# A selective scan whose input product stays in the PSUM banks of B

### What does this kernel compute?

```python
dA = jnp.einsum('bld,dn->bldn', delta, A)
dB_u = jnp.einsum('bld,bld,bln->bldn', delta, u, Bm)
...
dA_cumsum = jnp.exp(jnp.cumsum(shifted[:, ::-1], axis=1))[:, ::-1]
xs = jnp.cumsum(dB_u * dA_cumsum, axis=1) / (dA_cumsum + 1e-12)
y = jnp.einsum('bldn,bln->bld', xs, Cm)
return y + u * D
```

### What does the change do?

The product is written over B in `psB`, and the scan reads it there and writes `xs`. On VectorE the order of a step becomes q, product, scan; the waits for z and for x_end move with the first writes of q and xs. On TensorE `spread` is split: C of step N + 1 is spread after q of step N, B of N + 1 after the scan of N (`x_done`; `NBUF` = 2 is the count it starts with), at the end of the iteration. z is added up two steps later instead of one, and the side work's places on TensorE move from -5 to -1.

```diff
@@ -897,22 +897,22 @@
                 dve.wait_ge(s["du_ready"], i * 2 + 2)
                 for n in range(DST):
                     N, p, px = i * DST + n, n % NBUF, n % NX
-                    dve.wait_ge(s["B_ready"], N + 1)
-                    dve.wait_ge(s["z_done"], N + 1)
-                    dve.wait_ge(s["x_kept"], N + 1)
-                    dve.tensor_tensor(xs[:, px, :].rearrange("p (e l) -> p e l", l=GRID),
-                                      psB.rearrange("p b (e l) -> p (b e) l", l=GRID), head(du[:, ip, :]), ALU.mult)\
-                        .then_inc(s["dBu_done"], 1)
-                    side_work_at(3 * n, 0, work, i, ip, pre, post)
                     dve.wait_ge(s["m_ready"], N + 1)
                     dve.wait_ge(s["C_ready"], N + 1)
+                    dve.wait_ge(s["z_done"], N + 1)
                     dve.scalar_tensor_tensor(q[:, px, :], m[:, p, :], 1.0, psC.rearrange("p b c -> p (b c)"),
                                              ALU.add, ALU.mult).then_inc(s["q_done"], 1)
+                    side_work_at(3 * n, 0, work, i, ip, pre, post)
+                    dve.wait_ge(s["B_ready"], N + 1)
+                    dBu = psB.rearrange("p b (e l) -> p (b e) l", l=GRID)
+                    dve.tensor_tensor(dBu, dBu, head(du[:, ip, :]), ALU.mult).then_inc(s["dBu_done"], 1)
                     side_work_at(3 * n + 1, 0, work, i, ip, pre, post)
                     dve.wait_ge(s["a_ready"], N + 1)
+                    dve.wait_ge(s["x_kept"], N + 1)
                     dve.wait_ge(s["dBu_done"], N + 1)
-                    dve.tensor_tensor_scan(xs[:, px, :], a[:, p, :, :].rearrange("p e l -> p (e l)"), xs[:, px, :], 0.0,
-                                           ALU.mult, ALU.add).then_inc(s["x_done"], 1)
+                    dve.tensor_tensor_scan(xs[:, px, :], a[:, p, :, :].rearrange("p e l -> p (e l)"),
+                                           psB.rearrange("p b c -> p (b c)"), 0.0, ALU.mult, ALU.add)\
+                        .then_inc(s["x_done"], 1)
                     side_work_at(3 * n + 2, 0, work, i, ip, pre, post)
 
             side_work_alone(PRE, work, 0, 0)
@@ -1198,18 +1198,21 @@
             work |= dict(turn=turn, tail_B=tail_B, tail_C=tail_C, proj=proj, idft=idft, logits=logits,
                          out_turn=out_turn)
 
-            def spread(N, n, p):
+            def spread_C(N, n, p):
 
                 g, r = n // GR, n % GR
-                if not isinstance(N, int) or N >= 1:
-                    pe.wait_ge(s["dBu_done"], N)
-                for c in range(2):
-                    last = mm(psB[:, c, :], sel[:, r, :], head(stack[:, p, g, :])[:, c * HI:(c + 1) * HI, :])
-                last.then_inc(s["B_ready"], 1)
                 pe.wait_ge(s["q_done"], N + NBUF)
                 for c in range(2):
                     last = mm(psC[:, c, :], sel[:, GR + r, :], head(stack[:, p, g, :])[:, c * HI:(c + 1) * HI, :])
                 last.then_inc(s["C_ready"], 1)
+
+            def spread_B(N, n, p):
+
+                g, r = n // GR, n % GR
+                pe.wait_ge(s["x_done"], N + NBUF)
+                for c in range(2):
+                    last = mm(psB[:, c, :], sel[:, r, :], head(stack[:, p, g, :])[:, c * HI:(c + 1) * HI, :])
+                last.then_inc(s["B_ready"], 1)
 
             def add_up(N, p, c):
 
@@ -1222,28 +1225,26 @@
             def iteration(i, ip, pre, post):
                 N0 = i * DST
                 pe.wait_ge(s["bc_low"], (i + 1) * NR)
-                for n in range(2):
-                    spread(N0 + n, n, ip)
-                if post:
-                    for n in (2, 1):
-                        for c in range(2):
-                            add_up(N0 - n, (DST - n) % NX, c)
+                spread_C(N0, 0, ip)
+                spread_B(N0, 0, ip)
                 for n in range(DST):
-                    if n + 2 < DST:
-                        spread(N0 + n + 2, n + 2, ip)
-                    if n == 0:
+                    if n + 1 < DST:
+                        spread_C(N0 + n + 1, n + 1, ip)
+                    if n == 2:
 
                         if post:
                             pe.wait_ge(s["yg_ready"], i)
                         for c in range(2):
                             mm(psY[:, c, :], diagD[:, :], head(u[:, :])[:, c * HI:(c + 1) * HI, :], stop=False)
-                    side_work_at(3 * n, -5, work, i, ip, pre, post)
-                    if 1 <= n < DST - 1:
-                        add_up(N0 + n - 1, (n - 1) % NX, 0)
-                    side_work_at(3 * n + 1, -5, work, i, ip, pre, post)
-                    if 1 <= n < DST - 1:
-                        add_up(N0 + n - 1, (n - 1) % NX, 1)
-                    side_work_at(3 * n + 2, -5, work, i, ip, pre, post)
+                    side_work_at(3 * n, -1, work, i, ip, pre, post)
+                    if n >= 2 or post:
+                        add_up(N0 + n - 2, (DST + n - 2) % NX, 0)
+                    side_work_at(3 * n + 1, -1, work, i, ip, pre, post)
+                    if n >= 2 or post:
+                        add_up(N0 + n - 2, (DST + n - 2) % NX, 1)
+                    side_work_at(3 * n + 2, -1, work, i, ip, pre, post)
+                    if n + 1 < DST:
+                        spread_B(N0 + n + 1, n + 1, ip)
 
             side_work_alone(PRE, work, 0, 0)
             iterations(pe, iteration)
```

### What did one profiled run look like?

One profiled execution on the slowest core, in us unless ns is written; L12 is line 12 of the kernel. 1 busy time (PEld: TensorE's weight loads), 2 busy tenths in 40 slices (PEclk: granted clock), 3 DMA queues, 4 the chain that ended last, 5 costly groups with the idle time before them and its releaser, 6 DMA issues.

```text
span 2616.4 us, 22383 instructions
## 1 busy us (share of the span) xinstructions
PE 1910.8 (73%) x7084; PEld 847.4 (32%) x7084; DVE 2256.6 (86%) x1652; ACT 1492.2 (57%) x1950; POOL 1345.5 (51%) x614
## 2 busy tenths in 40 slices
PE   4576777687776787777876876868777678778764
PEld 2232223242332423333332422324233242224242
DVE  2599999999899988999999898898889998999812
ACT  3584547566475655655565654856547565457513
POOL 0558554943467434763549435484346843554310
PEclk9598888897898887888888878879779888889865
DMA  1000000000000000000000000000000000000000
GB/s 68 17 0 1 0 1 17 0 1 1 21 1 0 1 6 17 0 1 1 5 16 1 1 0 6 17 1 1 1 5 1 0 1 5 1 0 1 5 1 4
DMA packets 17397, 14.44 MB, mean 6 GB/s; under 512 B 8816, under 2 KB 17008, under 8 KB 17136
## 3 DMA queue, kind: packets, MB, share of 16 engines
q1 hardware_dynamic: 17264, 12.84, 1.6%
HBM read 10.71 MB, written 2.13 MB: 5 GB/s over the span
## 4 chain that ended last, share of the span: by engine, by line
DVE 36%; issue 29%; PE 19%; ACT 10%; POOL 5%; DVEq 1%; DMA 0%; POOLq 0%; SPq 0%; ACTq 0%
PE ps L925 19%; DVE xs L914 16%; DVE xs L903 8%; DVE q L909 3%; ACT a L632 2%; POOL z L428 2%; POOL room L379 2%; DVE room L703 1%; DVE room L778 1%; ACT m L636 1%; ACT L459 1%; ACT ln_r L461 1%; ACT room L539 1%; DVE room L861 1%; DVE room L871 1%
## 5 line engine op out<-in xcount | busy, mean ns | idle before, releaser
L428 POOL TENSOR_TENSOR z<-q,xs 128x1024 f32<-128x1024 f32 x384 | 944.8, 2461 | 966.5 <-DVE xs L914 799.4
L914 DVE TENSOR_TENSOR_SCAN xs<-a,xs 128x1024 f32<-128x1024 f32 x384 | 1047.3, 2727 | 0.2
L925 PE MATMUL ps<-z,half_ident 128*128 128x512 f32 x1536 | 897.6, 703 | 13.2 <-POOL z L428 13.2
L925 PE MATMUL ps<-stack,sel 96*128 96x512 bf16 (+1 forms) x2304 | 526.6, 354 | 299.3 <-DVE xs L903 207.9
L903 DVE TENSOR_TENSOR xs<-ps,du 128x1024 f32<-128x1024 f32 x384 | 462.5, 1204 | 86.8 <-PE ps L925 81.0
L636 ACT ACTIVATE m<-dsum,eps_col,Ahalf 128x1024 f32<-128x1024 f32 x384 | 472.2, 1230 | 0.6
L909 DVE SCALAR_TENSOR_TENSOR q<-m,ps 128x1024 f32<-128x1024 f32 x384 | 463.4, 1207 | 0.3
L632 ACT ACTIVATE a<-delta,Aneg 128x1008 f32<-128x1008 f32 x384 | 430.6, 1121 | 0.1
L925 PEld LDWEIGHTS ps<-z,half_ident 128*128 128x128 f32 x1536 | 326.2, 222 | 282.4 <-issue 221.1
L615 ACT ACTIVATE x_end<-xs 128x16 f32<-128x16 f32 x384 | 86.1, 224 | 562.9 <-DVE xs L914 562.3
L925 PEld LDWEIGHTS ps<-stack,sel 96*128 96x128 bf16 x2304 | 150.3, 103 | 717.2 <-DVE xs L903 349.0
(11 more groups left out here) (152 smaller groups left out, 1528.8 us busy)
## 6 DMA issues: line engine op xcount, KB each, us to landing
xin<-x_dram SPq DMA_DIRECT2D x16, 512.0 KB, 4.5
out_dram<-outT SPq DMA_DIRECT2D x16, 130.0 KB
pack<-packed_dram SPq DMA_DIRECT2D x1, 1276.5 KB, 6.0
room<-packed_dram SPq DMA_DIRECT2D x1, 992.0 KB, 7.9
```

What stands on the lines that cost most here:

```text
L428: pool.tensor_tensor(z[:, p, :], q[:, p, :], xs[:, p, :], ALU.mult).then_inc(s["z_done"], 1)
L914: dve.tensor_tensor_scan(xs[:, px, :], a[:, p, :, :].rearrange("p e l -> p (e l)"), xs[:, px, :], 0.0, ALU.mult, ALU.add).then_inc(s["x_do ...
L925: return pe.matmul(o, lhsT, rhs, start=start, stop=stop, skip_group_check=True)
```

### What were the times without the change?

| | before |
|---|---|
| measured time, median of 3 | 2616.75 us |
| profiled execution: its own time is its span | 2616.4 us |
| VectorE (DVE) busy | 2256.6 us (86%) |
| TensorE (PE) busy | 1910.8 us (73%) |
| ScalarE (ACT) busy | 1492.2 us (57%) |
| GpSimd (POOL) busy | 1345.5 us (51%) |
| mean granted TensorE clock | 0.831 of full speed |
| chain that ended last, largest shares | DVE 36%, issue 29%, PE 19%, ACT 10%, POOL 5% |

### Did it help?

Slower: a run takes 2.4% more time than it did.

The kernel after the change took 2687.03 us (median of 4 runs, 2683.51 to 2691.57), beside it the kernel before 2617.73 us: a ratio of 1.0241, 95% interval 1.0199 to 1.0284. The forecast was 2500 us.

What follows compares the result with a forecast made beforehand. The prediction took VectorE to bound the kernel in the scan steps, busy 2256.6 of 2616.4 us. Its sum was 2617 - 200 (scan) + 80 (late B), about 2500 us, range 2410 to 2610.

Steps and rivals of the forecast that it cites:

- 200 us off the scan: VectorE's scan: with one PSUM operand, 0.5 us less in each of 384 steps, 200 us, all on the path.
- the scan queues with GpSimd: Scan on VectorE and z on GpSimd exclude each other, both reading two SBUF operands; one scan lasted 7.69 us.
- the free scan for about 2.2 us: Scan on VectorE without queueing: about 2.2 us instead of 2.73 on average.
- a spread by itself fits under q: TensorE's spread of B, started only after the scan ends, is hidden by q alone, 1.2 us.
- 0.71 us for an average pair: Average time claimed for a pair of spread matmuls on TensorE, against 0.61 us for one behind its release.
- 55 waits: Late arrivals from TensorE before the change: 55 waits that cost 81 us.
- I allow 80 us more: Allowance for late B, now behind adds and side work in TensorE's program order: 80 us added.
- The strongest rival that the forecast named: TensorE's in-order chain bounds: further 0.6 us per step, 230 us lost, near 2730 us; slower by over 0.2%: 0.11.

### Why was the prediction wrong?

The forecast took 200 us off the scan, added 80 us for steps in which B comes late, and so came to 2500 us; the kernel took 2687.03 us, against 2617.73 us before.

The main cause of the loss: TensorE lost its lead. Before the change its program had the spreads of B and C two steps ahead of the side work and the adds, and a late B had q and the scan of the step before to hide it. Afterwards one pair of PSUM banks holds B from its spread to the end of the scan, and TensorE's program spreads C behind q and B at the end of the same iteration, behind the side work and the adds. Whatever delays TensorE in a step by more than q hides then reaches VectorE in that step. The product's idle time rose from 86.8 to 248.8 us, nearly all of it in 140 of the 384 steps. Neither engine is full (VectorE 78%, TensorE 72% busy): that each step takes as long as the slower of the two needs in it, and a quick step can't make up for a slow one, is how these rows are read here, not something measured by itself. In the one late step that was followed, TensorE's clock added to it: after 3.04 us without a matmul its granted clock was 0.50 while it spread B, the lower of its two levels (1.2 GHz), and by comparison with the same matmuls at full clock some 1.1 of the product's 2.51 us of waiting, an estimate, came from that. The mean granted clock of the whole run did not change (0.831 before, 0.832 after).

What shows it:

- With two pairs of banks for B, and TensorE a step ahead, the kernel took 2491.04 us against 2687.03, with the same number of matmuls; the idle time at the product was 0.2 us. (That run formed q with B instead of C, because the second pair had to come from C, and so C's matmuls no longer waited for q either; what the second pair does without that was not run.)
- With one pair held until the scan's end, the place of B did not matter much. With the adds behind B the product still waited 195.7 us and the kernel took 2703.28 us; with B ahead of both side work and adds, the product waited 0.4 us but q 253.8 us, and the kernel took 2647.87 us.
- The waits do not need the longer hold of the banks: with the product written to SBUF again, and B released by the product, but TensorE's new program kept, the product still waited 279.7 us and the kernel took 2839.75 us. With VectorE's new order alone and TensorE's old program, the product waited 0.2 us, q 88.7 us, and the kernel took 2654.38 us. The difference of those two, some 185 us, is the price of TensorE's new program when the scan reads SBUF. The first of them also ran at a lower mean granted clock (0.802 against 0.823); how much of the 185 us that makes was not taken apart.

Taken one after the other, over runs of three sets, the steps are +34 us for the order, +185 us for TensorE's program and -153 us for product and scan in PSUM. That they come to +66 us, near the +69 us measured, proves nothing: each step starts from the run in which the one before ended, so that any such three differences come to the whole. How much of the 185 us is the split of the spread, the later adds or the side work's places was not taken apart further.

Point by point:

- That the scan queues with GpSimd, because both read two operands from SBUF, and stops doing so with one in PSUM, was right. Before, a scan took 2276 to 7818 ns, after 2273 to 2290 ns; with the product put back in SBUF it took 2276 to 6172 ns. The Trainium skill says it too, under "SBUF — State Buffer", section "Who interferes with whom": a VectorE instruction with two SBUF inputs contends with a GpSimd instruction that reads SBUF, and one with at most one SBUF input, outside the two-port modes, does not. The traces agree: GpSimd's own 64x520 operation (L379) also went from 2015 to 1164 ns on average, and with the product back in SBUF to 2003 ns.
- The size of that saving was a little high: 169.5 us came off the scan, not 200. The forecast took the free scan for about 2.2 us, from the 2.16 us left of one that had waited; a free one takes 2.29 us. Nor did all of it reach the time where the waits for B were gone: with two pairs of banks for B, and the scan as short, the kernel was 138 us faster than before (2491.04 against 2628.8 beside it).
- That a spread by itself fits under q was right: 0.61 us from the scan's end, no wait at the product in a step without delay on TensorE. The forecast's 0.71 us for an average pair is misread, from a group that mixes two shapes: the 96x512 matmuls alone took 434 ns each before, 0.87 us a pair, still under q's 1.2 us. (Its 55 waits stand in the view of the waits, not in the rows it names.)
- The step that failed is "I allow 80 us more" for late arrivals of B. Measured: 162 us more at the product, twice that. The allowance started from the 81 us of waits before, but those were counted under a program that could be late by about a q and a scan (some 3.5 us) without cost: B of the next step was spread as soon as the product had read its banks. Under the new one only q's 1.2 us stand between the release of the banks and the product. The strongest rival that the forecast named, the in-order chain from q over C, side work and adds to B, is nearest to what happened (with the adds moved behind B the time was no shorter), with 0.42 us per step (162/384) more than before; its time of 2730 us stood for 0.81 us (80 + 230 us, over 384).
- Left out of the sum was the scan's own wait for the product that now stands straight ahead of it: 44.6 us of idle time at the scan. With VectorE's new order alone it was 35.5 us, and the kernel lost about 34 us. q, now first of the step, also has 32.6 us of idle time, 21.7 of it for m from ScalarE.

Taken together: -169.5 + 162.0 + 44.6 + 32.3 = +69.4 us, and the spans differ by 70.1 us; what is left out of this sum, 9.4 us more work on VectorE (9.0 of it the product, 1228 ns each in PSUM against 1204) and 8.7 us less idle time elsewhere, nearly cancels.

### What carries over to other kernels?

Keeping an intermediate in the PSUM banks where it was made lengthens the hold of those banks: count how far ahead the producer could run before and after, not only whether its next piece fits into the gap on average. Waits that a trace shows under a deep lead say little about those under a shallow one; go through the steps with side work, where an engine's waits of 2 to 3 us are hidden now, and ask what will hide them. Freeing the scan from GpSimd by an operand in PSUM took some 170 us off VectorE here, but of the runs with it only the one with a second pair of banks and TensorE a step ahead was faster than the kernel before. That run left C out of q to have the banks: the kernel's PSUM tensor has 8 banks, two each for `psY`, B, C and the side work, so whether a kernel with its whole result can keep the gain is not shown.

### What did the runs show of the hardware that was not expected?

The scan, when it waits for the product straight ahead of it on VectorE, starts later than an operation that does not need its neighbour's result: after the change the scan started 1.36 us behind its product's start, the product 1.11 us behind q's, with 1.2 us for each of them. Over 384 steps that showed as 44.8 us of idle time at the scan, against 0.2 us before, where q stood between the two. It does not take an operand in PSUM: with VectorE's new order alone, the product in SBUF, the idle time at the scan was 35.5 us.
